# Turning the keys' and queries' rows with four transposes per tile in one PSUM bank instead of six in two, in a test-time-training layer

## What was changed

For each block j TensorE makes two transposes in place of three: the queries' rows and the keys' rows with the high part first. All four turned blocks of a tile stand in `b_ps`; `a_ps` is no longer used for them. ScalarE copies all of them in one instruction once both blocks are turned, and writes block 2 of `kqT` by two more copies that exchange the upper and the lower 64 partitions. On VectorE the first of the blocks' turns, `flip(t, 1)`, moves from the end of `masked` to the start of `masked_rest`, and so behind `v_rows(t, 1)` and `qg_low(p)` (the low part of the queries' products). The call sites of `kqT_copy` change alike in the first, the repeated and the last step.

```diff
-        KQT_OUT = (slice(0, 3), slice(1, 4))
...
-            def kqT_copy(t, j):
-                act.wait_ge(kqT_mm, t.nth(J, j + 1))
-                src = (b_ps, a_ps)[j]
-                copy(kqT[:, j, KQT_OUT[t.par]], src[:, 0:3 * C].rearrange("p (k q) -> p k q", k=3)).then_inc(kqT_ev, 1)
+            def kqT_copy(t):
+                act.wait_ge(kqT_mm, t.nth(J, 2))
+                src = b_ps.rearrange("p (j k q) -> p j k q", j=J, k=2)
+                copy(kqT[:, :, KQT_KQ[t.par]], src)
+                keys = src[:, :, IS_K[t.par]]
+                copy(kqT[0:DS, :, 2], keys[DS:2 * DS])
+                copy(kqT[DS:2 * DS, :, 2], keys[0:DS]).then_inc(kqT_ev, 2)
...
                 V.tensor_tensor(ypick, x_ps[:, 0:C].unsqueeze(1).to_broadcast([P, 2, C]), pick[:, 0],
                                 ALU.mult).then_inc(picked, 1)
-                flip(t, 1)
...
             def masked_rest(t):
 
+                flip(t, 1)
                 dve.wait_ge(z_done, t.nth(1, 1))
...
-                dst = (b_ps, a_ps)[j]
+                dst = b_ps[:, 2 * j * C:2 * (j + 1) * C]
                 rows = ak[t.par][:, j].bitcast(F32)
-                sources = [rows[:, 4 * DS:6 * DS], rows[:, 6 * DS:8 * DS]]
-                sources.insert((0, 2)[t.par], qn[:, j].bitcast(F32))
+                sources = [rows[:, 4 * DS:6 * DS]]
+                sources.insert((0, 1)[t.par], qn[:, j].bitcast(F32))
                 for k, source in enumerate(sources):
                     last = nc.tensor.transpose(dst[:, k * C:(k + 1) * C], source, ident)
                 last.then_inc(kqT_mm, 1)
```

More of the change, by code:

```diff
@@ L708, in step @@
                 if main:
-                    kqT_copy(t, 0)
-                    kqT_copy(t, 1)
+                    kqT_copy(t)
                 if prev:
```

## The program it belongs to

```python
x = L0_attn_x                                  # 2 sequences x 4096 rows x 512 channels, fp32
xn = _layernorm(x, axis=-1)
# _L0_attn_ref(xn, ...): a second norm h of xn with gamma and beta, then
keys = h @ Wk.T + bk; queries = h @ Wq.T + bq  # 64 wide
values = h @ Wv.T + bv                         # 512 wide
def step(W, qkv):
    q_t, k_t, v_t = qkv
    y_t = W @ q_t
    err = W @ k_t - v_t
    return W - 0.01 * err[:, None] * k_t[None, :], y_t
s = xn + ys                                    # ys: the outputs y_t of the scan over the rows
# _L0_ffn_ref(xn, ...): xr, xk mix each row with the row before it
g = silu(sigmoid(xr @ W_r.T) * (square(relu(xk @ W_k.T)) @ W_v.T))
out = x + s * g
```

## Baseline

| | |
|---|---|
| median time of 3 executions | 1154.15 us (1154.14 to 1154.15) |
| the profiled execution | 1154.47 us, its span 1152.8 us |
| TensorE matmul (PE) busy | 1138.1 us, 99% of the span, at full granted clock in every slice |
| VectorE (DVE) busy | 1004.7 us, 87% |
| ScalarE (ACT) busy | 661.0 us, 57% |
| GpSimd (POOL) busy | 585.8 us, 51% |
| chain that ended last | PE 95%; DVE 3%; ACT 1%; issue 1%; POOL 1% |

### Its profile

One profiled execution on the slowest core, in us unless ns is written; L12 is line 12 of the kernel. 1 busy time (PEld: TensorE's weight loads), 2 busy tenths in 40 slices (PEclk: granted clock), 3 DMA queues, 4 the chain that ended last, 5 costly groups with the idle time before them and its releaser, 6 DMA issues.

```text
span 1152.8 us, 21385 instructions
## 1 busy us (share of the span) xinstructions
PE 1138.1 (99%) x6769; PEld 996.0 (86%) x6769; DVE 1004.7 (87%) x2115; ACT 661.0 (57%) x1464; POOL 585.8 (51%) x629
## 2 busy tenths in 40 slices
PE   8899999999999999999999999999999999999998
PEld 6688888888888888888888888888888888888886
DVE  8988988988888889888888888898888888888885
ACT  7555556555556555565555556556565555555553
POOL 2654555644455545556444555454554445554534
PEclk9999999999999999999999999999999999999999
DMA  5111110111110111101111101111011111011101
GB/s 204 38 46 56 46 55 19 55 45 55 45 52 21 47 53 45 55 19 53 45 55 45 55 18 55 45 45 55 24 49 45 55 45 55 18 55 45 37 28 38
DMA packets 29797, 55.39 MB, mean 48 GB/s; under 512 B 2384, under 2 KB 3024, under 8 KB 29776
## 3 DMA queue, kind: packets, MB, share of 16 engines
q1 hardware_dynamic: 28800, 54.53, 13.0%
q10 hardware_dynamic: 976, 0.60, 0.2%
HBM read 38.35 MB, written 16.78 MB: 48 GB/s over the span
## 4 chain that ended last, share of the span: by engine, by line
PE 95%; DVE 3%; ACT 1%; issue 1%; POOL 1%; POOLq 0%; DVEq 0%; ACTq 0%
PE f_ps L1274 64%; PE y_ps L1274 9%; PE s_ps L1518 6%; PE a_ps L1274 5%; PE x_ps L1457 4%; PE f_ps L1308 2%; PE b_ps L1487 2%; PE b_ps L1426 1%; PE a_ps L1426 1%; PE f_ps L1328 1%; DVE mix L935 0%; PE b_ps L1464 0%; PE a_ps L1449 0%; POOL v_lo L436 0%; DVE bn L895 0%
## 5 line engine op out<-in xcount | busy, mean ns | idle before, releaser
L436 POOL TENSOR_TENSOR v_lo<-v,v_hi 128x512 fp32r<-128x512 f32 x64 | 83.0, 1297 | 330.5 <-ACT v_hi L544 330.5
L1274 PE MATMUL f_ps<-xkT_hi,wfk_lo 128*128 128x256 f32 x512 | 150.0, 293 | 0.5 <-DVE v L995 0.5
L1274 PE MATMUL f_ps<-xkT_lo,wfk_hi 128*128 128x256 f32 x512 | 144.6, 282 | 0.0
L1274 PE MATMUL f_ps<-xkT_hi,wfk_hi 128*128 128x256 f32 x512 | 144.5, 282 | 0.0
L457 POOL TENSOR_TENSOR o<-o,g 128x512 f32<-128x512 f32 x62 | 97.1, 1566 | 84.4 <-DVE o L1096 84.4
L935 DVE SCALAR_TENSOR_TENSOR mix<-xt,rest_mu,mix 128x256 f32<-128x256 f32 x128 | 122.8, 982 | 7.5 <-ACT mix L544 7.5
L544 ACT ACTIVATE turn<-a_ps 128x128 f32<-128x128 f32 x192 | 55.6, 289 | 115.5 <-PE a_ps L1274 114.4
L1043 DVE TENSOR_TENSOR ypick<-x_ps,pick 128x256 f32<-128x256 f32 x160 | 67.5, 422 | 53.4 <-PE x_ps L1457 50.8
L1274 PE MATMUL f_ps<-wfv_hi,actT_lo 128*128 128x512 f32 x256 | 108.3, 423 | 0.4 <-ACT gate_r L694 0.3
L1274 PE MATMUL f_ps<-wr_hi,xrT_lo 128*128 128x512 f32 x248 | 108.4, 437 | 0.0
L424 POOL TENSOR_TENSOR xnT_lo<-xt,xnT_hi 128x1024 fp32r<-128x1024 f32 x31 | 68.4, 2207 | 78.2 <-ACT xnT_hi L544 78.2
(11 more groups left out here) (215 smaller groups left out, 3520.8 us busy)
## 6 DMA issues: line engine op xcount, KB each, us to landing
x_in<-x SPq DMA_DIRECT2D x32, 512.0 KB, 3.3
x_res<-x SPq DMA_DIRECT2D x32, 512.0 KB, 4.1
out<-o SPq DMA_DIRECT2D x64, 256.0 KB, 2.0
stage<-Wv_t SPq DMA_DIRECT2D x2, 512.0 KB, 7.5
g<-Wfk_t SPq DMA_DIRECT2D x2, 512.0 KB, 10.7
x_res<-Wr_t SPq DMA_DIRECT2D x2, 512.0 KB, 11.9
gate_r<-Wfv_t SPq DMA_DIRECT2D x1, 512.0 KB, 13.2
o<-Wfv_t SPq DMA_DIRECT2D x1, 512.0 KB, 14.0
```

The source lines that it names most:

```text
L436: nc.gpsimd.tensor_tensor(v[t.par][1][:, j], v32, v[t.par][0][:, j].bitcast(F32), ALU.subtract).then_inc(v_lo, 1)
L1274: return nc.tensor.matmul(out_, lhsT, rhs, start=start, stop=stop)
```

## Timing with the edit

| | before | changed |
|---|---|---|
| median of 5 executions each, same chip | 1154.14 us | 1148.88 us (1148.79 to 1149.16) |
| span of the profiled execution | 1152.8 us | 1147.1 us |

A forecast was written before the change was run, and what follows sets the result against it. TensorE, busy for 99%, was taken to bound the kernel: 1154.15 - 7.0 us of removed transposes = 1147.1 us. With 0 to 0.1 us per tile allowed for new waits, the forecast was 1147.4 us, range 1146.5 to 1150.2.

The forecast's parts named there:

- The transposes' place in the queue, 7.0 us: On TensorE, two of six transposes per tile go, 0.11 us each: 0.22 us per tile, 7.0 us over 32 tiles.
- Around the change it has no gap: On TensorE, no gap around the change, so any instruction taken away is worth its full place in the queue.
- The moved turn as a mere guard: On VectorE, moving the turn gives back 0.24 to 0.31 us ahead of the queries' low part, so no new repeating wait.
- The three copies ready about 1.2 us after the last transpose: On ScalarE, copied blocks ready about 1.2 us after the last transpose, near 622.8; the products reading them keep about 0.7 us.
- ScalarE's next copies, put 0.2 us later: On ScalarE, the next copies start some 0.2 us later, which VectorE can take up, having waited 0.39 us for the products.
- VectorE's masks earlier by the transposes' 0.22 us: On VectorE, the masks follow the products and so come earlier too, with TensorE 0.22 us earlier.
- The allowance of 0 to 0.1 us per tile for a new wait: No new repeating wait was expected; 0 to 0.1 us per tile was allowed for one.

## Afterwards

### Why the prediction held in its total and not in its parts

The main cause of the measured outcome, 5.3 us less: TensorE, which sets the end, lost 0.22 us of transposes in each of 32 tiles, and the moved block turn on VectorE brought forward a result, the low part of the queries' products, that TensorE was already waiting for. Both are needed: with the turn put back the kernel took 1159.19 us, 4.6 us more than the kernel before. With the turn alone moved, the kernel went from 1154.60 to 1151.15 us. With the transposes removed as well, and straight copies on ScalarE (each reads the partitions that it writes) in place of the exchanging ones, it took 1144.38 us. The exchange took 4.4 us back: 1148.78 us beside 1144.38 in the same set of runs. Against the kernel before of each set the turn is worth 3.45 us, the transposes with straight copies 10.36 - 3.45 = 6.9 us, and the exchange -4.4 us. These three are differences in this order and add up by their making to the 5.96 us that the change measured in that set (1154.74 to 1148.78); it measured 5.3 us when it was timed first, so the shares hold within some 0.7 us. The turn put back with straight copies was not run. That the total came within the stated range is in part luck: a gain of 3.4 us from the turn and a loss of 4.4 us from the exchange, neither of them in the sum, nearly cancelled.

**The transposes' place in the queue, 7.0 us: right as a ceiling.** 0.66 us for six became 0.44 us for four. In the middle tiles the kernel with four transposes and straight copies had a period 0.25 us below that with the turn alone moved (35.04 and 34.79 us). Some 0.03 us of it came in other intervals, and these were not followed up. In the changed kernel as it stands the transposes are worth less: with two unused ones put back per tile it took 1152.43 us, and its period rose by 0.12 us and not by 0.22, since the rest only took the place of a wait (they also delayed ScalarE's copies by 0.11 us).

**"Around the change it has no gap": wrong, the step that failed.** TensorE waited 0.08 us in each tile of the kernel before for the low part of the queries' products. No idle time is printed for it, and TensorE is busy for 99% in every kernel here. It shows from start to start: four transposes and the next matmul take 0.36 us where nobody is waited for, and 0.44 us at this place. The prediction had both times, 628.55 for the end of the low part and 628.61 for the matmul, and read the 0.06 us between them as room. In the changed kernel the same distance is 0.05 us, and TensorE had waited 0.12 us. Where there was no wait, the distance was 0.29 to 0.30 us in two kernels (the turn alone moved; one unexchanged copy), but only 0.07 us in two others (straight copies; two unused transposes put back): the distance by itself hardly tells, the time from start to start does. The Trainium skill, "Perfetto Trace Analysis", section "Identifying the Most-Contended Engine", says that matmul busy time is a poor measure of a kernel's headroom; the traces here agree, with 99% in the kernel before (1154.60 us) and 99% in the one with a single unexchanged copy (1143.88 us).

**The moved turn as a mere guard: right that it was needed, mis-sized.** It was said to save the change from a new wait. It also removed the old one: alone it gave 3.4 us, period 35.13 to 35.04 us. And with the turn put back the changed kernel took 1159.19 us, slower than the kernel before: TensorE waited twice per tile, for the low part (0.63 us from start to start in place of 0.36) and for VectorE's second values (0.17 us).

**The three copies ready about 1.2 us after the last transpose: mis-sized.** They were ready after 1.41 us (619.12 to 620.53), of which the copies took 1.38; 0.13 us of it is there because the first exchanging copy did not start under the large one. The products still had 0.47 us to spare in middle tiles, so they did not wait for the copies. ScalarE's next copies, put 0.2 us later, came 0.54 us later, counted from the first transpose (1.50 before, 2.04 changed).

**VectorE's masks earlier by the transposes' 0.22 us: wrong.** Counted from the first transpose they came 0.07 us later (3.40 before, 3.47 changed), because they now follow `bg_lo` on VectorE, which waits for ScalarE's copy `bg_hi`, and no longer wait for the products. This is how a price of 0.13 us on ScalarE, an engine busy for 59%, reached TensorE: against straight copies every step from `bg_hi` to the queries' low part moved by 0.13 us, and the wait grew from nothing to 0.12 us, over 31 tiles about 3.7 of the 4.4 us. A second delay came on the same way: the sum `z<-turn` behind the masks now ran beside GpSimd's `v_lo` and took 0.34 us in place of 0.28, and from the first mask to the low part it was 3.16 us, where it was 3.11 with the turn alone moved and with the single unexchanged copy. The kernel with straight copies has this 0.05 us as well; what it costs by itself was not tested.

**The allowance of 0 to 0.1 us per tile for a new wait.** For a new wait at the matmul that takes the queries' low part 0 to 0.1 us were allowed; it was 0.04 us more than before. The forecast of 1147.4 us was 1.5 us low; the first tile, which it had taken like all others, accounts for most of that: 37.89 us before, 38.59 us changed, 0.9 us above the 37.67 us that the saved 0.22 us would have left. There the products waited for the copies (they began at 25.36 us, 0.48 us after the values' last matmul at 24.88, where its place in the queue was 0.23 us after it), and VectorE's sum `z<-turn` then ran into GpSimd's subtraction. The timeline of the changed kernel's first tile:

```profile
26.98 1.30 POOL L435 TENSOR_TENSOR v_lo<-v,v_hi 128x512 fp32r<-128x512 f32 x1 [14.38 <-ACT v_hi L543]
...
27.14 1.29 DVE L1016 TENSOR_TENSOR z<-turn 128x128 f32<-128x128 f32 x1
...
29.62 0.49 PE L1273 MATMUL a_ps<-ypick,z 128*128 128x128 f32 x2 [0.65 <-DVE ypick L1024]
```

The same sum took 0.67 us in the kernel before, where GpSimd had begun 0.75 us earlier, since ScalarE's copies ahead of its `v_hi` ended earlier; in both kernels the sum ended 0.15 us after GpSimd. Over four kernels the end of this sum and the length of the first tile move together: 27.68 and 37.89 us before, 27.79 and 37.95 with the single unexchanged copy, 28.30 and 38.47 with straight copies, 28.43 and 38.59 changed. That this is the reason for the first tile's loss is argued from these rows, and was not tested by itself.

### What to carry to other kernels

Measure TensorE's waits from start to start, against the same pair of instructions where nothing is waited for; a result that ends 0.05 us ahead of the matmul that takes it may hide a wait (0.08 us here) and is not yet room. When instructions are taken off the engine that sets the end, the next producer in line must come earlier by the same time, or the gain turns into a wait; look for what stands ahead of that producer on its own engine and is needed only later. Count what moves to an idle engine by what stands behind it there, and not by that engine's busy share.

### What the runs showed of the hardware

- A ScalarE copy of 64x256 that wrote the first 64 partitions and read the other 64 started only when the 128x512 copy ahead of it had ended (0.61 us after its start); reading the first 64, it started after 0.49 us. A second small copy, on the other half, started 0.39 and 0.38 us after the first, at its end (0.38 and 0.37 us). A 128x256 copy let the next one start 0.26 us after itself, with a length of 0.38 us. For VectorE, the Trainium skill, "VectorE: DVE Perf Modes", section "Two Vector instructions with no wait between them", states as a model that an instruction is held until all earlier ones have finished when an input starts in another group of 32 partitions than the last read from the same memory (SBUF or PSUM), or its output in another than the last write to it; these ScalarE rows follow the same pattern.
- In the first tile of all seven kernels VectorE's sum `z<-turn`, with two operands in SBUF, ended 0.14 to 0.15 us after GpSimd's `v_lo`, whatever its start; it lasted 0.67 to 1.31 us. In the middle tiles it took 0.28 us where GpSimd's `v_lo` had ended before it began, and 0.34 us, again ending 0.15 us after `v_lo`, in the four kernels with three copies on ScalarE, where it had not. The Trainium skill, "SBUF — State Buffer", section "SBUF: two separate sides", states that VectorE and GpSimd hold their shared port pair exclusively for an instruction, also for a VectorE operation with two SBUF inputs against a GpSimd operation that reads SBUF; the trace agrees.
